# A one-core transformer kernel: earlier fills, padded mask rows and scalar-engine query copies in the setup; another order of gates and experts, other ranks and norms in the feed-forward

## The chip, the cores and the metric

The kernel runs on one core of one Trainium2 chip. The metric is device time in microseconds, the median of three runs; lower is better.

## The reference, cut to what matters

Four blocks are added to a residual of 1024 rows of 128. The change acts on the start of the first (projections, mask) and on the second (norms, gates, experts), and in small on the last (the ranks of its gates).

```python
x = x + L0_xattn(LN(x), ctx, mask)   # 16 heads of 8; q, k, v projections; softmax over 6404 keys
x = x + L0_ffn(LN(x))                # below
x = x + L1_xattn(LN(x), LN(ctx))     # 16 heads of 64; scores clipped at +-11
x = x + L1_ffn(LN(x))                # 8 experts, top 2 by softmax weight

def L0_ffn(x):                       # 16 experts, top 4
    xn = x * rsqrt(mean(x * x) + 1e-5) * norm_scale
    logits = xn @ wg + bg
    vals, idx = top_k(logits, 4); gates = softmax(vals)
    h = einsum('th,ehd->etd', xn, w1) + b1
    a = minimum(h[..., ::2], 7.0); b = clip(h[..., 1::2], -7.0, 7.0)
    s = a * sigmoid(1.702 * a) * (b + 1.0)
    y = einsum('eti,eih->eth', s, w2) + b2
    return einsum('eth,te->th', y, gate_full)
```

## The kernel before

All engines run their own program, held together by semaphores; products that need more than half precision are done as three half-precision products of high and low parts. In the setup VectorE prepares masks and weights, copies and splits the queries of four head groups, takes bounds that decide between two forms of the first attention (here the windowed one, over 1664 keys), and then the keys of 16 chunks are projected, with the mask as a fourth product per chunk. The feed-forward norms twice, transposes, makes the logits, ranks them pairwise on VectorE, makes the gates, transposes them, adds the gated bias product, and then goes through 16 experts; each has two blocks of products (up and down), two reads of them by ScalarE, two steps of VectorE and eight gated adds. One pair of PSUM banks groups (S) holds the up products of one expert, so the next waits until ScalarE has read it. Two norms follow, and the second attention, which fills the time from about 609 us to about 2035 us.

Of the kernel before, what the change touches and what calls it, by code (L numbers as in the profile page):

```python
# [24 lines left out]
P = 128  # L25
# [85 lines left out]
def build(nc, x, ctx, ctx_t, mask, consts, mask_sel, w0, b0, bv0, norm_scale, wg0, bg0, ew0, b2,  # L111
          ln1, w1, wo, bo, wg1, we1, out):
    with ExitStack() as stack:
# [44 lines left out]
        wmask_rows = r.take(WCOLS + WCOLS % 2, F16)[0:WROWS, 0:WCOLS]  # L158
        wsel = r.take(WC * P, F16)[0:WROWS, :]
# [16 lines left out]
        r = Region(arena, v0_at)  # L176
# [4 lines left out]
        assert r.at <= v0_at + KT4 * H * (VW0 + 1) // 2  # L181
# [43 lines left out]
        bos = r.take(D)  # L225
        assert r.at <= W1_AT
# [73 lines left out]
        rec1 = r.take(2 * QT)  # L300
        nbias = r.take(2 * EWBUF).rearrange("p (b n) -> p b n", b=EWBUF)
# [28 lines left out]
        raw_zeroed = sem("raw_zeroed")  # L330
        dve_step = sem("dve_step")
# [8 lines left out]
        cT_hi_ready = sem("cT_hi_ready")  # L340
        crow_ready = sem("crow_ready")
# [193 lines left out]
        @block.gpsimd  # L535
        def _(pool):
            steps = [0]

            def step(ins):

                steps[0] += 1
                ins.then_inc(pool_step, 1)
                pool.wait_ge(pool_step, steps[0])

            nc.gpsimd.memset(c_raw[:, KT - 1:KT4, :], 0.0).then_inc(raw_zeroed, 1)
            pool.wait_ge(w0_split, 2)
            step(nc.gpsimd.memset(wv, 0.0))
            nc.gpsimd.memset(wv[:, :, :, W0:W0 + 1], 1.0).then_inc(wv_const, 1)
            for c in range(KC):
                n = slice(512 * c, 512 * (c + 1))  # L550
                pool.wait_ge(yf_ready, c + 1)
                nc.gpsimd.tensor_copy(cn_hi[:, n], yf[:, c % 2, :]).then_inc(cn_hi_ready, 1)
                pool.wait_ge(cn_hi_ready, c + 1)
                nc.gpsimd.tensor_tensor(cn_lo[:, n], yf[:, c % 2, :], cn_hi[:, n], ALU.subtract).then_inc(cn_done, 1)

            for e in range(E0):
                pool.wait_ge(ld_ew[e % EWBUF], 16 * (e // EWBUF + 1))
                nc.gpsimd.tensor_scalar(nbias[:, e % EWBUF, :], ewb[:, e % EWBUF, 3 * P:3 * P + 2], -1.0, LIMIT,
                                        ALU.mult, ALU.add).then_inc(nb_ready, 1)
# [6 lines left out]
        def _(act):  # L566
# [32 lines left out]
            for g in range(QUADS):  # L599
                act.wait_ge(q0_psum, g + 1)  # L600
                if g >= 2:
                    act.wait_ge(q0_done, g - 1)
                nc.scalar.activation(probs[:, g % 2, :], S[:, g % 2, :], ACT.Identity, bias=qkcol[:, g:g + 1],
                                     scale=SA / (SA * SW * math.sqrt(W0))).then_inc(q0_f, 1)
# [137 lines left out]
            def gates():  # L742
                act.wait_ge(ld_w1, 48)
                nc.scalar.activation(w1_hi, w1f, ACT.Copy, scale=SW).then_inc(w1_hi_ready, 1)
                act.wait_ge(gmax_done, 1)
                nc.scalar.activation(gate[:, :, :], lg[:, :, :], ACT.Exp).then_inc(gexp_done, 1)
                act.wait_ge(gateT_ready, 1)
                nc.scalar.activation(gT, T4[0:E0, 2:4, :].rearrange("p b n -> p (b n)"), ACT.Copy, scale=-1.0)\
                    .then_inc(gateT_copied, 1)
                nc.scalar.preload_act_table(ACT.Sigmoid)  # L750

            expert_act(0, gates)
            for e in range(1, E0):
                expert_act(e)
# [63 lines left out]
        def _(pe):  # L818
# [46 lines left out]
            def window0():  # L865

                pe.wait_ge(w0_split, 2)
                pe.wait_ge(cT_hi_ready, 2)
# [102 lines left out]
            def attention0(C0, NC):  # L971
# [6 lines left out]
                pe.wait_ge(cT_hi_ready, 4)  # L978
# [118 lines left out]
            def expert_y(e):  # L1097
                pe.wait_ge(s_ready, e + 1)
                if e:
                    pe.wait_ge(y_added, e)  # L1100
# [5 lines left out]

            expert_h(0)

            pe.wait_ge(gates_ready, 1)
            for t in range(QT):  # L1110
                last = nc.tensor.transpose(T4[0:E0, 2 + t // 4, (t % 4) * P:(t % 4 + 1) * P], gate[:, t, :], ident)
            last.then_inc(gateT_ready, 1)
            pe.wait_ge(gateT_copied, 1)
            for t in range(QT):
                last = nc.tensor.matmul(T4[:, t // 4, (t % 4) * P:(t % 4 + 1) * P], gT[:, t * P:(t + 1) * P], b2s,
                                        start=True, stop=True)
            last.then_inc(b2_ready, 1)
            for e in range(E0):
# [116 lines left out]
        def _(dve):  # L1235
# [66 lines left out]
            dve.wait_ge(ld_mask, 112)  # L1302
            nc.vector.tensor_scalar(mask_rows, mask_i, -MASKED, MASKED, ALU.mult, ALU.add)
            step(nc.vector.tensor_scalar(wmask_rows, wmask_i, -MASKED, MASKED, ALU.mult, ALU.add))
            nc.vector.tensor_copy(msel, msel_f)
            nc.vector.tensor_copy(wsel, wsel_f).then_inc(w0_split, 1)
            step(nc.vector.memset(bounds, -3.0e38))
            step(nc.vector.tensor_reduce(bounds[0:WROWS, 0:1], wmask_rows, AX.X, ALU.max))
# [4 lines left out]
            for g in range(QUADS):  # L1313
                dve.wait_ge(q0_f, g + 1)
                if g:
                    dve.wait_ge(q0_done, g)
                step(nc.vector.tensor_copy(qs[:, g, :], probs[:, g % 2, :]))
# [6 lines left out]
            dve.wait_ge(ld_ctx_t, 16)  # L1324
# [5 lines left out]
                .then_inc(bounds_ready, 1)  # L1330
            dve.wait_ge(boundsT_ready, 1)
# [21 lines left out]
            def window0():  # L1353

                dve.wait_ge(cT_hi_ready, 1)
                n = slice(W0KEY, SK)
                nc.vector.scalar_tensor_tensor(out=cT_lo[:, n], in0=cT[:, n], scalar=SA, in1=cT_hi[:, n],
                                               op0=ALU.mult, op1=ALU.subtract).then_inc(cT_hi_ready, 1)
                dve.wait_ge(ld_ctx, 32)
                for g in range(QUADS):  # L1360
                    for c in range(WC):
                        n = WC * g + c
                        k = wks[:, g, WCK * c:WCK * (c + 1)]
                        for t in range(KT4 * n // (WC * QUADS), KT4 * (n + 1) // (WC * QUADS)):
                            last = nc.vector.bn_stats(cbn[:, t, :], c_raw[:, t, :])
# [50 lines left out]
            def attention0(C0, NC):  # L1416

                dve.wait_ge(ld_ctx, 32)
                for t in range(KT4):
# [3 lines left out]
                for g in range(QUADS):  # L1423
                    for j in range(4):
# [7 lines left out]
                                               op0=ALU.mult, op1=ALU.subtract).then_inc(cT_hi_ready, 1)  # L1432
                dve.wait_ge(cT_hi_ready, 4)
# [133 lines left out]

            layer_norm(xres, xhat)
            row_stats(xhat)
            step(finish_stats(bst, stat[:, 0:QT], xmean, xvar))  # L1570
            step(nc.vector.tensor_tensor(xmean, xmean, xmean, ALU.mult))
            rsqrt_var(nc.vector.tensor_tensor(xvar, xvar, xmean, ALU.add), xstd, xrstd)
            dve.wait_ge(ld_ffn0, 64)
            for t in range(QT):
                last = nc.vector.scalar_tensor_tensor(out=xn[:, t, :], in0=xhat[:, t, :], scalar=xrstd[:, t:t + 1],
# [4 lines left out]
            def ranks(src, n, rk, buf, k):  # L1580


                gt = buf[:, 0:QT * n * n].rearrange("p (t e f) -> p t e f", e=n, f=n)
                eq = buf[:, QT * n * n:2 * QT * n * n].rearrange("p (t e f) -> p t e f", e=n, f=n)
                tri = cst[:, C_TRI:C_TRI + E0 * E0].rearrange("p (e f) -> p e f", e=E0)[:, 0:n, 0:n]
                for t in range(QT):
                    of = src[:, t, :].unsqueeze(1).to_broadcast([P, n, n])
                    to = src[:, t, :].unsqueeze(2).to_broadcast([P, n, n])
                    nc.vector.tensor_tensor(gt[:, t, :, :], of, to, ALU.is_gt)
                    last = nc.vector.tensor_tensor(eq[:, t, :, :], of, to, ALU.is_equal)  # L1590
                step(last)
                for t in range(QT):
                    last = nc.vector.tensor_tensor(eq[:, t, :, :], eq[:, t, :, :], tri, ALU.mult)
                step(last)
                step(nc.vector.tensor_tensor(gt, gt, eq, ALU.add))
                step(nc.vector.tensor_reduce(rk, gt, AX.X, ALU.add))
                step(nc.vector.tensor_scalar(rk, rk, k - 0.5, None, ALU.is_lt))

# [3 lines left out]
            ranks(lg, E0, rank, fab[:, 3 * SQ:7 * SQ], TOP0)  # L1602
            step(nc.vector.tensor_reduce(gmax, lg[:, :, :], AX.X, ALU.max))
            nc.vector.tensor_tensor(lg[:, :, :], lg[:, :, :], gmax.unsqueeze(2).to_broadcast([P, QT, E0]),
                                    ALU.subtract).then_inc(gmax_done, 1)
            dve.wait_ge(gexp_done, 1)
# [21 lines left out]
            def expert_add(e):  # L1628
                dve.wait_ge(y_ready, e + 1)
                dve.wait_ge(y_added, e + 1)  # L1630
# [8 lines left out]
            dve.wait_ge(b2_ready, 1)  # L1639
            nc.vector.tensor_tensor(xres[:, :, :], xres[:, :, :], y8, ALU.add).then_inc(y_added, 1)  # L1640
            for e in range(E0):
                if e + 1 < E0:
                    expert_s(e + 1)
                if e == 1:
                    dve.wait_ge(w1_hi_ready, 1)
                    nc.vector.scalar_tensor_tensor(out=w1_lo, in0=w1f, scalar=SW, in1=w1_hi, op0=ALU.mult,
                                                   op1=ALU.subtract).then_inc(w1_split, 1)
                expert_add(e)
            dve.wait_ge(y_added, E0 + 1)

            layer_norm(xres, xhat)
            layer_norm(xhat, xn, hat_ready)
            dve.wait_ge(hat_ready, 3)
            dve.wait_ge(hatT_ready, 3)
# [85 lines left out]
            for passes in range(2):  # L1740
# [7 lines left out]
                if passes == 0:  # L1748
                    ranks(gate1, E1, rank1, probs[:, 0, :], TOP1)
# [105 lines left out]
```

## Time and profile before

| | before |
|---|---|
| median of three runs | 2089.94 us (2088.45 to 2094.43) |
| profiled execution | 2090.28 us, span 2088.5 us |
| PE busy | 1859.6 us (89%) |
| DVE busy | 1813.1 us (87%) |
| ACT busy | 1627.0 us (78%) |
| granted TensorE clock, mean | 0.957 of full speed |
| granted clock, 54 to 80 us (key projections) | 0.50 |
| granted clock, 482 to 500 us (gates to second expert) | 0.67 |
| granted clock, 520 to 590 us (experts) | 0.98 |

The profile is one execution on the chip, its times in microseconds from the start of the span. PE is TensorE, DVE VectorE, ACT ScalarE, POOL GpSimd. Busy time is that in which an engine works on an instruction; the chain is the work that ended last, followed back from the end, each piece with its start, its length, its engine, what it wrote and its line (xN joins N instructions).

### The profile page before, as it was taken

The page shows a single profiled execution, that of the slowest core. Times are in us where ns is not written, and L with a number is a line of the kernel's source. Part 1 is how long each engine was busy: PE and PEld are TensorE (multiplying, and loading weights), DVE is VectorE, ACT ScalarE, POOL GpSimd, SP SyncE. Part 2 cuts the span into 40 slices and gives each one's busy share as a digit, 9 for nine tenths or more (in the row PEclk, how much of TensorE's full clock was granted, in tenths as well). Part 3 has the DMA queues.
Part 4 walks back from the last instruction along what each step waited for, and adds up shares of the span by engine and source line. Part 5 has one row for each costly group of instructions (what it writes and reads, how often), then busy time and mean ns, then how long its engine had stood idle before and what let it go on. Part 6 is the DMA issues. An engine that isn't in the chain of part 4 may idle for free.

```text
span 2088.5 us, 62943 instructions
## 1 busy us (share of the span) xinstructions
PE 1859.6 (89%) x28767; PEld 1097.7 (53%) x28767; DVE 1813.1 (87%) x1870; ACT 1627.0 (78%) x1679; POOL 33.5 (2%) x49
## 2 busy tenths in 40 slices
PE   2878888857959999999999999999999999999985
PEld 0322222224545666666666666666666666666663
DVE  7888888636779999989999999998999999999966
ACT  1756666645649999989899998898999989899960
POOL 1120000000000000000000000000000000000000
PEclk7689999978979999999999999999999999999997
DMA  4000000020100000000000000000000000000000
GB/s 158 1 1 1 1 1 1 1 49 15 52 1 2 3 3 3 3 2 2 3 3 3 3 3 2 3 3 2 3 3 2 3 2 3 3 3 3 3 2 11
DMA packets 12554, 18.80 MB, mean 9 GB/s; under 512 B 5362, under 2 KB 10004, under 8 KB 12156
## 3 DMA queue, kind: packets, MB, share of 16 engines
q1 hardware_dynamic: 11736, 13.89, 2.2%
q8 instruction: 229, 3.75, 0.7%
q10 hardware_dynamic: 548, 0.83, 0.1%
q14 instruction: 41, 0.34, 0.1%
HBM read 14.19 MB, written 0.52 MB: 7 GB/s over the span
## 4 chain that ended last, share of the span: by engine, by line
PE 62%; DVE 23%; ACT 10%; issue 4%; DMA 1%; ACTq 0%; POOL 0%; DVEq 0%; POOLq 0%
PE S L1163 20%; PE A L1180 8%; PE A L1184 7%; PE A L1182 7%; PE A L907 4%; DVE probs L1384 4%; PE A L943 4%; DVE xhat L1699 4%; DVE arena L1696 4%; ACT arena L792 3%; ACT arena L797 3%; DVE arena L1679 2%; DVE arena L1691 2%; PE S L1093 1%; PE A L1137 1%
## 5 line engine op out<-in xcount | busy, mean ns | idle before, releaser
L1163 PE MATMUL S<-arena 64*128 64x512 f16 x4896 | 600.9, 378 | 2.4 <-DVE arena L1679 1.4
L1696 DVE SCALAR_TENSOR_TENSOR arena<-arena 128x2048 f16<-128x2048 f32 x204 | 467.6, 2292 | 78.8 <-ACT arena L797 78.5
L1180 PEld LDWEIGHTS A<-arena 128*128 128x128 bf16 x4896 | 443.0, 98 | 140.2 <-issue 89.2
L1180 PE MATMUL A<-arena 128*128 128x65 f16 x4896 | 479.5, 193 | 9.7 <-DVE xhat L1699 6.4
L1182 PE MATMUL A<-arena 128*128 128x64 f16 x4896 | 476.6, 192 | 0.0
L792 ACT ACTIVATE arena<-S 128x1024 f32<-128x1024 f32 x408 | 396.4, 1025 | 92.0 <-PE S L1163 91.9
L1182 PEld LDWEIGHTS A<-arena 128*128 128x128 bf16 x4896 | 447.7, 98 | 0.0
L797 ACT ACTIVATE arena<-arena 128x2048 f32<-128x2048 f32 x204 | 390.1, 1912 | 6.5
L1163 PEld LDWEIGHTS S<-arena 64*128 64x128 f16 x4896 | 200.1, 94 | 268.7 <-issue 43.7
L1184 PE MATMUL A<-arena 128*128 128x65 f16 x3264 | 317.1, 194 | 0.0
L1184 PE MATMUL A<-arena,xhat 128*128 128x65 f16 x3264 | 317.0, 194 | 0.0
L1184 PEld LDWEIGHTS A<-arena 128*128 128x128 f16 x3264 | 298.2, 97 | 0.0
L1184 PEld LDWEIGHTS A<-arena,xhat 128*128 128x128 f16 x3264 | 298.2, 97 | 0.0
L639 ACT ACTIVATE arena<-S 128x1024 f32<-128x1024 f32 x208 | 200.6, 1022 | 110.7 <-PE S L930 110.7
L1384 DVE TENSOR_REDUCE probs<-A 128x2 f32<-128x832 f32 (+1 forms) x312 | 246.7, 821 | 36.0 <-PE A L907 29.2
L1699 DVE TENSOR_TENSOR xhat<-probs 128x2048 f16<-128x2048 f32 x102 | 233.8, 2293 | 3.5
L1699 DVE TENSOR_TENSOR xhat<-arena 128x2048 f16<-128x2048 f32 x102 | 233.8, 2292 | 3.5
L794 ACT ACTIVATE probs<-S 128x1024 f32<-128x1024 f32 x204 | 196.8, 1020 | 1.7 <-PE S L1163 1.7
L794 ACT ACTIVATE arena<-S 128x1024 f32<-128x1024 f32 x204 | 196.8, 1020 | 0.0
L1180 PEld LDWEIGHTS A<-arena,probs 128*128 128x128 bf16 x1632 | 147.7, 98 | 48.4 <-DVE xhat L1699 30.6
L907 PE MATMUL A<-arena 128*128 128x416 f16 x480 | 136.6, 358 | 35.8 <-DVE probs L1384 32.9
L1180 PE MATMUL A<-arena,probs 128*128 128x65 f16 x1632 | 159.8, 193 | 4.5 <-DVE xhat L1699 3.8
(236 smaller groups left out, 2436.3 us busy)
## 6 DMA issues: line engine op xcount, KB each, us to landing
arena<-in_ctx_t SPq DMA_DIRECT2D x1, 3328.0 KB, 13.5
arena<-in_ew SPq DMA_DIRECT2D x16, 193.0 KB, 2.4
arena<-in_w SPq DMA_DIRECT2D x1, 1024.0 KB, 8.1
probs<-in_w ACTq DMA_DIRECT2D x1, 576.0 KB, 5.0
xres<-in_x SPq DMA_DIRECT2D x1, 512.0 KB, 5.8
arena<-in_w SPq DMA_DIRECT2D x1, 512.0 KB, 8.4
arena<-in_wo SPq DMA_DIRECT2D x1, 512.0 KB, 3.8
arena<-in_we SPq DMA_DIRECT2D x1, 512.0 KB, 4.6
```

The lines of the kernel that those rows point to most:

```text
L639: nc.scalar.activation(wp[:, k % PBUF, :], S[:, half, :], ACT.Exp, scale=1.0 / SCORE)\
L792: nc.scalar.activation(dst, S[:, half, :], ACT.Relu, bias=CLIP, scale=-scale).then_inc(s_read, 1)
L794: nc.scalar.activation(dst, S[:, half, :], ACT.Exp, bias=SHIFT1, scale=scale).then_inc(s_read, 1)
L797: nc.scalar.activation(probs1[g % PROBS], probs1[g % PROBS], ACT.Exp, bias=CLIP + SHIFT1, scale=-1.0).then_inc(relu_exp, 1)
L907: last = nc.tensor.matmul(o[:, i - at, 0:WCK], wqz[:, n // 2 % QZ, j, P * q:P * (q + 1)], wks[:, n // 2, WCK * kc:WCK * (kc + 1)], start=T ...
L1163: last = nc.tensor.matmul(S4[:, 2 * half + a, :], k[rows, keys], q[rows, p % 2, n], start=(i == 0), stop=(i == 2))
L1180: nc.tensor.matmul(o, p_hi, v1[:, t, a, D1:VW], start=(t == 0 and q % 3 == 0 and a == 0), stop=False, skip_group_check=True)
L1182: nc.tensor.matmul(o[:, 0:D1], p_hi, v1[:, t, a, 0:D1], start=False, stop=False, skip_group_check=True)
L1184: last = nc.tensor.matmul(o, plow1[g % 2][:, at:at + P], v1[:, t, a, D1:VW], start=False, stop=(t == KT - 1), skip_group_check=True)
L1384: nc.vector.tensor_reduce(wmp[:, n % 2, at:at + banks], src, AX.X, ALU.max).then_inc(ring_free, 1)
L1696: nc.vector.scalar_tensor_tensor(out=plow1[g % 2], in0=w, scalar=EXP_LO, in1=hi, op0=ALU.max, op1=ALU.subtract).then_inc(low_done, 1)
L1699: nc.vector.tensor_tensor(plow1[g % 2], w, hi, ALU.subtract).then_inc(low_done, 1)
```

## The change

In the setup GpSimd fills the mask rows, the mask selector and the value tiles at its start and waits for nothing; the staging buffers of the mask move so that this is allowed. The mask product contracts over 128 rows, zeros below the 14 real ones. ScalarE writes each query group twice, so VectorE's copy is dropped. The low half of the context, for the window, is made before the bounds, and four row statistics run behind the transposes of the bounds. In the feed-forward the second norm's deviation is computed from the first's, the ranks use one comparison in bf16 with sums by halving, the gates' exponential runs ahead of the experts, two experts' up products and one's down products come ahead of the gate transposes, the bias product comes after the third expert's up products, and the split of the second attention's weights is spread out: its high part after the fourth expert, its low part after the last norm. The norms ahead of the second attention are merged into one. New semaphores, and the same edits in the branch that is not taken here, are left out below.

```diff
@@ -173,12 +173,12 @@
 
         yf = arena[:, xT_at:xT_at + SQ].rearrange("p (b n) -> p b n", b=2)
 
-        r = Region(arena, v0_at)
+        r = Region(arena, qz_at)
         mask_i = r.take(512, I32)[0:KC, :]
         msel_f = r.take(KC * P)[0:KC, :]
         wmask_i = r.take(WCOLS, I32)[0:WROWS, :]
         wsel_f = r.take(WC * P)[0:WROWS, :]
-        assert r.at <= v0_at + KT4 * H * (VW0 + 1) // 2
+        assert r.at <= qz_at + (H - QUADS) * SQ // 2
 
         r = Region(arena)
         probs0 = [probs[:, 0, :], probs[:, 1, :], r.take(SQ), r.take(SQ)]
...
@@ -223,6 +223,8 @@
         wg0s = r.take(E0)
         bg0s = r.take(E0)
         bos = r.take(D)
+        pairs0 = r.take(QT * E0 * E0, BF16)
+        halves0 = r.take(QT * E0 * E0, BF16)
...
@@ -298,6 +300,8 @@
         decide = r.take(8)
         window = r.take(1, I32)
         rec1 = r.take(2 * QT)
+        tri16 = r.take(E0 * E0, BF16).rearrange("p (e f) -> p e f", e=E0)
+        tri_col = r.take(E0)
...
@@ -543,7 +549,8 @@
                 pool.wait_ge(pool_step, steps[0])
 
             nc.gpsimd.memset(c_raw[:, KT - 1:KT4, :], 0.0).then_inc(raw_zeroed, 1)
-            pool.wait_ge(w0_split, 2)
+            nc.gpsimd.memset(wmask_rows, 0.0)
+            nc.gpsimd.memset(wsel, 0.0).then_inc(pads_zeroed, 1)
             step(nc.gpsimd.memset(wv, 0.0))
             nc.gpsimd.memset(wv[:, :, :, W0:W0 + 1], 1.0).then_inc(wv_const, 1)
...
@@ -600,8 +607,10 @@
                 act.wait_ge(q0_psum, g + 1)
                 if g >= 2:
                     act.wait_ge(q0_done, g - 1)
-                nc.scalar.activation(probs[:, g % 2, :], S[:, g % 2, :], ACT.Identity, bias=qkcol[:, g:g + 1],
-                                     scale=SA / (SA * SW * math.sqrt(W0))).then_inc(q0_f, 1)
+                for dst in (probs[:, g % 2, :], qs[:, g, :]):
+                    last = nc.scalar.activation(dst, S[:, g % 2, :], ACT.Identity, bias=qkcol[:, g:g + 1],
+                                                scale=SA / (SA * SW * math.sqrt(W0)))
+                last.then_inc(q0_f, 1)
                 if g == 1:
                     act.wait_ge(ld_ctx_t, 16)
...
@@ -739,19 +748,20 @@
                 act.wait_ge(h_read, e + 1)
                 nc.scalar.activation(fb[j], fb[j], ACT.Relu, bias=2 * LIMIT, scale=-1.0).then_inc(b_ready, 1)
 
-            def gates():
-                act.wait_ge(ld_w1, 48)
-                nc.scalar.activation(w1_hi, w1f, ACT.Copy, scale=SW).then_inc(w1_hi_ready, 1)
-                act.wait_ge(gmax_done, 1)
-                nc.scalar.activation(gate[:, :, :], lg[:, :, :], ACT.Exp).then_inc(gexp_done, 1)
+            def copy_gates():
                 act.wait_ge(gateT_ready, 1)
-                nc.scalar.activation(gT, T4[0:E0, 2:4, :].rearrange("p b n -> p (b n)"), ACT.Copy, scale=-1.0)\
+                nc.scalar.activation(gT, T4[0:E0, 0:2, :].rearrange("p b n -> p (b n)"), ACT.Copy, scale=-1.0)\
                     .then_inc(gateT_copied, 1)
-                nc.scalar.preload_act_table(ACT.Sigmoid)
-
-            expert_act(0, gates)
-            for e in range(1, E0):
-                expert_act(e)
+
+            nc.scalar.preload_act_table(ACT.Exp)
+            act.wait_ge(gmax_done, 1)
+            nc.scalar.activation(gate[:, :, :], gate[:, :, :], ACT.Exp).then_inc(gexp_done, 1)
+            nc.scalar.preload_act_table(ACT.Sigmoid)
+            for e in range(E0):
+                expert_act(e, copy_gates if e == 1 else None)
+                if e == 3:
+                    act.wait_ge(ld_w1, 48)
+                    nc.scalar.activation(w1_hi, w1f, ACT.Copy, scale=SW).then_inc(w1_hi_ready, 1)
             act_sqrt(act, 5, xstd, xvar)
             act_sqrt(act, 6, xstd, xvar)
             act.wait_ge(hatT_ready, 3)
...
@@ -865,7 +875,7 @@
             def window0():
 
                 pe.wait_ge(w0_split, 2)
-                pe.wait_ge(cT_hi_ready, 2)
+                pe.wait_ge(cT_lo_ready, 1)
                 for g in range(QUADS):
...
@@ -1097,25 +1107,31 @@
             def expert_y(e):
                 pe.wait_ge(s_ready, e + 1)
                 if e:
-                    pe.wait_ge(y_added, e)
+                    pe.wait_ge(y_added, max(e, 2))
                 for t in range(QT):
                     o = T4[:, 2 * ((e + 1) % 2) + t // 4, (t % 4) * P:(t % 4 + 1) * P]
                     last = nc.tensor.matmul(o, fs[e % 2][:, t * P:(t + 1) * P], ewb[:, e % EWBUF, 2 * P:3 * P],
                                             start=True, stop=True)
                 last.then_inc(y_ready, 1)
 
+            def bias_product():
+                pe.wait_ge(gateT_copied, 1)
+                for t in range(QT):
+                    last = nc.tensor.matmul(T4[:, t // 4, (t % 4) * P:(t % 4 + 1) * P], gT[:, t * P:(t + 1) * P], b2s,
+                                            start=True, stop=True)
+                last.then_inc(b2_ready, 1)
+
             expert_h(0)
-
+            expert_h(1)
+            expert_y(0)
             pe.wait_ge(gates_ready, 1)
             for t in range(QT):
-                last = nc.tensor.transpose(T4[0:E0, 2 + t // 4, (t % 4) * P:(t % 4 + 1) * P], gate[:, t, :], ident)
+                last = nc.tensor.transpose(T4[0:E0, t // 4, (t % 4) * P:(t % 4 + 1) * P], gate[:, t, :], ident)
             last.then_inc(gateT_ready, 1)
-            pe.wait_ge(gateT_copied, 1)
-            for t in range(QT):
-                last = nc.tensor.matmul(T4[:, t // 4, (t % 4) * P:(t % 4 + 1) * P], gT[:, t * P:(t + 1) * P], b2s,
-                                        start=True, stop=True)
-            last.then_inc(b2_ready, 1)
-            for e in range(E0):
+            expert_h(2)
+            bias_product()
+            expert_y(1)
+            for e in range(2, E0):
                 if e + 1 < E0:
                     expert_h(e + 1)
                 expert_y(e)
...
@@ -1300,34 +1316,39 @@
                                            op1=ALU.subtract).then_inc(hatT_copied, 1)
 
             dve.wait_ge(ld_mask, 112)
+            dve.wait_ge(pads_zeroed, 1)
             nc.vector.tensor_scalar(mask_rows, mask_i, -MASKED, MASKED, ALU.mult, ALU.add)
-            step(nc.vector.tensor_scalar(wmask_rows, wmask_i, -MASKED, MASKED, ALU.mult, ALU.add))
+            step(nc.vector.tensor_scalar(wmask_rows[0:WROWS, 0:WCOLS], wmask_i, -MASKED, MASKED, ALU.mult, ALU.add))
             nc.vector.tensor_copy(msel, msel_f)
-            nc.vector.tensor_copy(wsel, wsel_f).then_inc(w0_split, 1)
+            nc.vector.tensor_copy(wsel[0:WROWS, :], wsel_f).then_inc(w0_split, 1)
             step(nc.vector.memset(bounds, -3.0e38))
-            step(nc.vector.tensor_reduce(bounds[0:WROWS, 0:1], wmask_rows, AX.X, ALU.max))
+            step(nc.vector.tensor_reduce(bounds[0:WROWS, 0:1], wmask_rows[0:WROWS, 0:WCOLS], AX.X, ALU.max))
             nc.vector.tensor_reduce(bounds[:, 2:3], b0s[:, QUADS:2 * QUADS], AX.X, ALU.max, apply_absolute_value=True)
             dve.sem_inc(k0_done, 4)
             dve.sem_inc(v0_done, 4)
 
             for g in range(QUADS):
                 dve.wait_ge(q0_f, g + 1)
-                if g:
-                    dve.wait_ge(q0_done, g)
-                step(nc.vector.tensor_copy(qs[:, g, :], probs[:, g % 2, :]))
                 step(nc.vector.scalar_tensor_tensor(out=qs[:, g, :], in0=qs[:, g, :], scalar=cst[:, C_NLOW_Q:C_NLOW_Q + 1],
                                                     in1=probs[:, g % 2, :], op0=ALU.mult, op1=ALU.add))
                 nc.vector.tensor_reduce(qbound[:, g:g + 1], qs[:, g, :], AX.X, ALU.max, apply_absolute_value=True)\
                     .then_inc(q0_done, 1)
 
 
-            dve.wait_ge(ld_ctx_t, 16)
+            dve.wait_ge(cT_hi_ready, 1)
+            n = slice(W0KEY, SK)
+            nc.vector.scalar_tensor_tensor(out=cT_lo[:, n], in0=cT[:, n], scalar=SA, in1=cT_hi[:, n],
+                                           op0=ALU.mult, op1=ALU.subtract).then_inc(cT_lo_ready, 1)
             step(nc.vector.tensor_reduce(cmax, cT, AX.X, ALU.max, apply_absolute_value=True))
             step(nc.vector.tensor_tensor(bounds[:, 1:2], wmax, cmax, ALU.mult))
             dve.wait_ge(q0_done, QUADS)
             step(nc.vector.tensor_reduce(decide[:, 0:1], qbound, AX.X, ALU.max))
             nc.vector.tensor_scalar(bounds[:, 3:4], decide[:, 0:1], cst[:, C_VROW:C_VROW + 1], None, ALU.mult)\
                 .then_inc(bounds_ready, 1)
+            STATS_AT = [4] + [12 + 40 * i // (WC * QUADS - 1) for i in range(WC * QUADS)]
+            dve.wait_ge(ld_ctx, 32)
+            for t in range(STATS_AT[0]):
+                nc.vector.bn_stats(cbn[:, t, :], c_raw[:, t, :])
             dve.wait_ge(boundsT_ready, 1)
             for j, (start, end, op) in enumerate(((WC, WROWS, ALU.max), (0, WC, ALU.max),
                                                   (P, 2 * P, ALU.add), (2 * P, 3 * P, ALU.max),
@@ -1352,17 +1373,12 @@
 
             def window0():
 
-                dve.wait_ge(cT_hi_ready, 1)
-                n = slice(W0KEY, SK)
-                nc.vector.scalar_tensor_tensor(out=cT_lo[:, n], in0=cT[:, n], scalar=SA, in1=cT_hi[:, n],
-                                               op0=ALU.mult, op1=ALU.subtract).then_inc(cT_hi_ready, 1)
-                dve.wait_ge(ld_ctx, 32)
                 for g in range(QUADS):
                     for c in range(WC):
                         n = WC * g + c
                         k = wks[:, g, WCK * c:WCK * (c + 1)]
-                        for t in range(KT4 * n // (WC * QUADS), KT4 * (n + 1) // (WC * QUADS)):
-                            last = nc.vector.bn_stats(cbn[:, t, :], c_raw[:, t, :])
+                        for t in range(STATS_AT[n], STATS_AT[n + 1]):
+                            nc.vector.bn_stats(cbn[:, t, :], c_raw[:, t, :])
                         dve.wait_ge(wk_f, n + 1)
                         nc.vector.scalar_tensor_tensor(out=k, in0=k, scalar=cst[:, C_NLOW_K:C_NLOW_K + 1],
                                                        in1=wkf[:, n % 4, :], op0=ALU.mult, op1=ALU.add).then_inc(wk_done, 1)
...
@@ -1565,44 +1580,60 @@
                 .then_inc(attn0_done, 1)
             dve.wait_ge(attn0_done, 1)
 
+            def second_norm():
+
+                step(nc.vector.tensor_tensor(xvar, xrstd, xrstd, ALU.mult))
+                rsqrt_var(nc.vector.tensor_scalar(xvar, xvar, -EPS, 1.0 + EPS, ALU.mult, ALU.add), xstd, xvar)
+
             layer_norm(xres, xhat)
-            row_stats(xhat)
-            step(finish_stats(bst, stat[:, 0:QT], xmean, xvar))
-            step(nc.vector.tensor_tensor(xmean, xmean, xmean, ALU.mult))
-            rsqrt_var(nc.vector.tensor_tensor(xvar, xvar, xmean, ALU.add), xstd, xrstd)
+            second_norm()
+            nc.vector.tensor_copy(tri16, cst[:, C_TRI:C_TRI + E0 * E0].rearrange("p (e f) -> p e f", e=E0))
+            nc.vector.tensor_reduce(tri_col, cst[:, C_TRI:C_TRI + E0 * E0].rearrange("p (e f) -> p f e", e=E0), AX.X,
+                                    ALU.add)
             dve.wait_ge(ld_ffn0, 64)
             for t in range(QT):
-                last = nc.vector.scalar_tensor_tensor(out=xn[:, t, :], in0=xhat[:, t, :], scalar=xrstd[:, t:t + 1],
+                last = nc.vector.scalar_tensor_tensor(out=xn[:, t, :], in0=xhat[:, t, :], scalar=xvar[:, t:t + 1],
                                                       in1=nscale, op0=ALU.mult, op1=ALU.mult)
             last.then_inc(hat_ready, 1)
             step(nc.vector.tensor_tensor(xres[:, :, :], xres[:, :, :], xhat[:, :, :], ALU.add))
 
-            def ranks(src, n, rk, buf, k):
-
-
-                gt = buf[:, 0:QT * n * n].rearrange("p (t e f) -> p t e f", e=n, f=n)
-                eq = buf[:, QT * n * n:2 * QT * n * n].rearrange("p (t e f) -> p t e f", e=n, f=n)
-                tri = cst[:, C_TRI:C_TRI + E0 * E0].rearrange("p (e f) -> p e f", e=E0)[:, 0:n, 0:n]
+            def ranks(src, n, rk, k):
+
+
+                tri = tri16[:, 0:n, 0:n]
+                ge = pairs0[:, 0:QT * n * n].rearrange("p (t e f) -> p t e f", e=n, f=n)
+                other = halves0[:, 0:QT * n * n].rearrange("p (t e f) -> p t e f", e=n, f=n)
                 for t in range(QT):
-                    of = src[:, t, :].unsqueeze(1).to_broadcast([P, n, n])
-                    to = src[:, t, :].unsqueeze(2).to_broadcast([P, n, n])
-                    nc.vector.tensor_tensor(gt[:, t, :, :], of, to, ALU.is_gt)
-                    last = nc.vector.tensor_tensor(eq[:, t, :, :], of, to, ALU.is_equal)
+                    last = nc.vector.tensor_tensor(ge[:, t, :, :], src[:, t, :].unsqueeze(1).to_broadcast([P, n, n]),
+                                                   src[:, t, :].unsqueeze(2).to_broadcast([P, n, n]), ALU.is_ge)
                 step(last)
-                for t in range(QT):
-                    last = nc.vector.tensor_tensor(eq[:, t, :, :], eq[:, t, :, :], tri, ALU.mult)
-                step(last)
-                step(nc.vector.tensor_tensor(gt, gt, eq, ALU.add))
-                step(nc.vector.tensor_reduce(rk, gt, AX.X, ALU.add))
+                step(nc.vector.tensor_tensor(ge, ge, tri.unsqueeze(1).to_broadcast([P, QT, n, n]), ALU.mult))
+                h = n // 2
+                step(nc.vector.tensor_tensor(other[:, :, 0:h, :], ge[:, :, 0:h, :], ge[:, :, h:n, :], ALU.add))
+                while h > 1:
+                    h //= 2
+                    step(nc.vector.tensor_tensor(other[:, :, 0:h, :], other[:, :, 0:h, :], other[:, :, h:2 * h, :],
+                                                 ALU.add))
+                h = n
+                while h > 2:
+                    h //= 2
+                    step(nc.vector.tensor_tensor(ge[:, :, :, 0:h], ge[:, :, :, 0:h], ge[:, :, :, h:2 * h], ALU.add))
+                step(nc.vector.tensor_tensor(rk, ge[:, :, :, 0], ge[:, :, :, 1], ALU.add))
+                step(nc.vector.tensor_tensor(rk, rk, other[:, :, 0, :], ALU.subtract))
+                step(nc.vector.tensor_tensor(rk, rk, tri_cols(n).unsqueeze(1).to_broadcast([P, QT, n]), ALU.add))
                 step(nc.vector.tensor_scalar(rk, rk, k - 0.5, None, ALU.is_lt))
+
+            def tri_cols(n):
+
+                return tri_col[:, E0 - n:E0]
 
             dve.wait_ge(logits_ready, 1)
             step(nc.vector.tensor_tensor(lg[:, :, :], T4[:, 2, 0:QT * E0].rearrange("p (t e) -> p t e", e=E0),
                                          bg0s.unsqueeze(1).to_broadcast([P, QT, E0]), ALU.add))
-            ranks(lg, E0, rank, fab[:, 3 * SQ:7 * SQ], TOP0)
             step(nc.vector.tensor_reduce(gmax, lg[:, :, :], AX.X, ALU.max))
-            nc.vector.tensor_tensor(lg[:, :, :], lg[:, :, :], gmax.unsqueeze(2).to_broadcast([P, QT, E0]),
+            nc.vector.tensor_tensor(gate[:, :, :], lg[:, :, :], gmax.unsqueeze(2).to_broadcast([P, QT, E0]),
                                     ALU.subtract).then_inc(gmax_done, 1)
+            ranks(lg, E0, rank, TOP0)
             dve.wait_ge(gexp_done, 1)
             step(nc.vector.tensor_tensor(gate[:, :, :], gate[:, :, :], rank[:, :, :], ALU.mult))
             step(nc.vector.tensor_reduce(gsum, gate[:, :, :], AX.X, ALU.add))
...
@@ -1627,7 +1658,8 @@
 
             def expert_add(e):
                 dve.wait_ge(y_ready, e + 1)
-                dve.wait_ge(y_added, e + 1)
+                if e:
+                    dve.wait_ge(y_added, e + 1)
                 y = T4[:, 2 * ((e + 1) % 2):2 * ((e + 1) % 2) + 2, :].rearrange("p b (t d) -> p (b t) d", d=D)
                 for t in range(QT):
                     last = nc.vector.scalar_tensor_tensor(out=xres[:, t, :], in0=y[:, t, :],
...
@@ -1636,22 +1668,27 @@
                 last.then_inc(y_added, 1)
 
             expert_s(0)
-            dve.wait_ge(b2_ready, 1)
-            nc.vector.tensor_tensor(xres[:, :, :], xres[:, :, :], y8, ALU.add).then_inc(y_added, 1)
             for e in range(E0):
                 if e + 1 < E0:
                     expert_s(e + 1)
-                if e == 1:
-                    dve.wait_ge(w1_hi_ready, 1)
-                    nc.vector.scalar_tensor_tensor(out=w1_lo, in0=w1f, scalar=SW, in1=w1_hi, op0=ALU.mult,
-                                                   op1=ALU.subtract).then_inc(w1_split, 1)
                 expert_add(e)
+                if e == 0:
+                    dve.wait_ge(b2_ready, 1)
+                    dve.wait_ge(y_added, 1)
+                    nc.vector.tensor_tensor(xres[:, :, :], xres[:, :, :], y8, ALU.add).then_inc(y_added, 1)
             dve.wait_ge(y_added, E0 + 1)
 
-            layer_norm(xres, xhat)
-            layer_norm(xhat, xn, hat_ready)
-            dve.wait_ge(hat_ready, 3)
-            dve.wait_ge(hatT_ready, 3)
+            row_stats(xres)
+            rsqrt_var(finish_stats(bst, stat[:, 0:QT], xmean, xvar), xstd, xrstd)
+            second_norm()
+            step(nc.vector.tensor_tensor(xrstd, xrstd, xvar, ALU.mult))
+            for t in range(QT):
+                last = nc.vector.tensor_scalar(xn[:, t, :], xres[:, t, :], xmean[:, t:t + 1], xrstd[:, t:t + 1],
+                                               ALU.subtract, ALU.mult)
+            last.then_inc(hat_ready, 1)
+            dve.wait_ge(w1_hi_ready, 1)
+            nc.vector.scalar_tensor_tensor(out=w1_lo, in0=w1f, scalar=SW, in1=w1_hi, op0=ALU.mult,
+                                           op1=ALU.subtract).then_inc(w1_split, 1)
             step(nc.vector.memset(v1[:, KT - 1, :, :], 0.0))
             nc.vector.memset(v1[:, 0:KT - 1, :, 2 * D1:VW], 1.0)
             nc.vector.memset(v1[0:LAST, KT - 1, :, 2 * D1:VW], 1.0).then_inc(v1_const, 1)
...
@@ -1746,7 +1783,7 @@
                 step(nc.vector.tensor_tensor(gate1[:, :, :], gate1[:, :, :],
                                              grec.unsqueeze(2).to_broadcast([P, QT, E1]), ALU.mult))
                 if passes == 0:
-                    ranks(gate1, E1, rank1, probs[:, 0, :], TOP1)
+                    ranks(gate1, E1, rank1, TOP1)
                     step(nc.vector.tensor_tensor(gate1[:, :, :], gate1[:, :, :], rank1[:, :, :], ALU.mult))
             for t2 in range(0, QT, 2):
                 dve.wait_ge(ex1_ready, t2 + 2)
```

## Rows read from the trace of the kernel before

**Rows 1.** The chain, 0 to 75 us: start, length, engine, written tile, line.

```profile
22.19 5.32 DVE arena L1317
...
30.19 0.70 DVE arena L1317
...
54.71 0.35 PE S L878
55.05 0.35 PE S L879
55.40 0.46 PE S L880
```

**Rows 2.** Groups by line, 0 to 140 us: count, busy, mean ns, idle before.

```profile
L547 POOL MEMSET arena<- 128x6656 f32 x1 | 5.7, 5650 | 20.3 <-DVE arena L1306 20.3
```

**Rows 3.** The chain, 450 to 760 us, columns as in rows 1.

```profile
488.34 6.46 PE S L1093 x8
...
597.34 1.66 DVE small L1259 x8
```

More of the change, by code:

```diff
@@ L157, in build @@
         mask_rows = r.take(512, F16)[0:KC, :]
-        wmask_rows = r.take(WCOLS + WCOLS % 2, F16)[0:WROWS, 0:WCOLS]
-        wsel = r.take(WC * P, F16)[0:WROWS, :]
+        wmask_rows = r.take(WCOLS + WCOLS % 2, F16)
+        wsel = r.take(WC * P, F16)
         qz_at = r.at
@@ L330, in build @@
         raw_zeroed = sem("raw_zeroed")
+        pads_zeroed = sem("pads_zeroed")
         dve_step = sem("dve_step")
@@ L340, in build @@
         cT_hi_ready = sem("cT_hi_ready")
+        cT_lo_ready = sem("cT_lo_ready")
         crow_ready = sem("crow_ready")
@@ L977, in attention0 @@
                 pe.wait_ge(w0_split, 2)
-                pe.wait_ge(cT_hi_ready, 4)
+                pe.wait_ge(cT_lo_ready, 2)
                 with pe.Fori(0, NC) as c:
@@ L1416, in attention0 @@
             def attention0(C0, NC):
-                dve.wait_ge(ld_ctx, 32)
-                for t in range(KT4):
+                for t in range(STATS_AT[0], KT4):
                     last = nc.vector.bn_stats(cbn[:, t, :], c_raw[:, t, :])
@@ L1431, in attention0 @@
                 nc.vector.scalar_tensor_tensor(out=cT_lo[:, n], in0=cT[:, n], scalar=SA, in1=cT_hi[:, n],
-                                               op0=ALU.mult, op1=ALU.subtract).then_inc(cT_hi_ready, 1)
-                dve.wait_ge(cT_hi_ready, 4)
+                                               op0=ALU.mult, op1=ALU.subtract).then_inc(cT_lo_ready, 1)
+                dve.wait_ge(cT_lo_ready, 2)
                 dve.wait_ge(tr_done, KC)
```

## The prediction

> Both attentions are left alone, and they fill most of the span; the change acts on serial stretches around them, where one engine's order of work sets the time. I go through these by the chain.
>
> Setup. The chain runs on VectorE through the four query groups. The first copy takes 5.32 us because GpSimd fills 5.65 us at the same moment; the others take 0.70 us [rows 1, 2]. With the fills done early and the copies on the scalar engine, whose activation of that size takes about 1.1 us and hides behind VectorE's remaining 2.5 us per group, 5.32 + 3 x 0.70 = 7.4 us go. Moving the low split of the context ahead of the decision is neutral: 1.9 us earlier, 1.9 us fewer later. In the key projections TensorE is the limit, at half clock, and the 14-row mask product takes 0.46 us, as does the one after it, where the others take 0.35 us [rows 1]. Full rows should give back up to 0.22 us x 16 = 3.5 us; VectorE's own 1.4 us per chunk leaves about 2.5 us of it. Setup: -10 us.
>
> Feed-forward. The algebraic second norm drops row statistics of 1.66 us and some small steps, about -2.3 us before the logits and -4.7 us after the experts [rows 3]. The low split of the weights moved there costs about +1 us. Ranks take 13 us before and about 10 us after, but the larger gain is order: the second expert's first products now start at 488.34 us, 22.7 us after the logits, and take 6.46 us [rows 3]. By following the waits I put the third after that 30 us behind the logits; in the steady beat of 6.0 us this is 8 us earlier than now. The scalar engine's weight copy inside the loop gives back about 1 us. Feed-forward: -14 us. The last ranks give about 1 us.
>
> Sum: 2089.9 - 10 - 14 - 1 = 2065 us.
>
> The strongest way to end slower: the trimmed pauses alter TensorE's granted clock so that it sags a little in the long second attention, where 1% of some 1400 us is 14 us; 3% there would give about 2105 us.
>
> I predict 2066 us, between 2058 and 2076 us, with chances 0.95 for faster, 0.03 for the same and 0.02 for slower.

## The result and the profile after

The median of four runs fell from 2089.7 us (2088.45 to 2094.43) to 2061.73 us (2058.7 to 2063.45), 28.0 us less; ratio 0.9863, 95% interval 0.9847 to 0.9879. The profiled execution after the change is the quickest of its four, 2058.7 us with a span of 2056.4 us, so the 32.1 us between the two spans are some 4 us more than the medians give.

A stage here is a stretch of the chain between two events that both kernels have. Cut at the same events, the spans differ so:

| stretch | before, us | after, us | difference |
|---|---|---|---|
| start to first key product | 54.20 | 47.31 | -6.9 |
| key stage, up to the fill behind the last key split | 27.76 | 20.38 | -7.4 |
| from there to the end of the first attention | 361.88 | 361.68 | -0.2 |
| norms and transposes, to the first step on the logits | 21.78 | 19.15 | -2.6 |
| logits to the end of the last gated add | 125.74 | 117.04 | -8.7 |
| norms and transposes, to the first product of the second attention's projections | 17.35 | 13.03 | -4.3 |
| projections and second attention | 1435.92 | 1433.79 | -2.1 |
| the rest | 43.87 | 44.02 | +0.2 |

The events of before that set the two stretches in which most is gained:

```profile
54.20 0.51 PE S L877
...
79.50 0.47 PE S L880
...
81.96 0.50 DVE probs L1370
...
465.62 0.30 DVE small L1600
...
591.36 1.66 DVE small L1259 x8
```

The 2.1 us of the second attention belong to the execution and not to the change: in the four other traces below that have the new code around it, the same stretch took 1435.7 to 1436.5 us.

The chain after the change, 0 to 130 us (start, length, what), with the lines that answer to [rows 1]:

```profile
24.95 0.61 ACT arena L616
25.57 0.74 issue
26.30 1.13 ACT probs L611
27.43 1.01 ACT arena L611
...
28.47 1.30 DVE arena L1332
...
33.46 1.80 DVE arena L1340
35.26 7.01 DVE small L1342
...
47.31 0.50 PE S L887
47.81 0.35 PE S L888
48.16 0.35 PE S L889
48.50 0.35 PE S L890
48.85 0.35 PE S L887
...
67.69 0.50 DVE probs L1386
```

The copies are gone from VectorE. It now waits for ScalarE's second write twice, 1.46 us ahead of the first query group, whose split starts at 22.98 us, and 0.51 us ahead of the third, and the mask product (L890) takes 0.35 us like the others. The fill that answers to [rows 2] has the same length and runs at the start (timeline after the change):

```profile
1.88 5.65 POOL L554 MEMSET arena<- 128x6656 f32 x1
```

The larger surprise is the clock. Windows of the key stage before (columns: window, its length, busy time and count of PE, PEld, DVE, ACT, POOL, then granted clock, DMA share, GB/s):

```profile
54.00:62.00 8.00, 7.80 (x20) 1.90 (x20) 4.71 (x18) 4.43 (x8) 0.00 (x0) 0.50 0.00 0
62.00:70.00 8.00, 8.00 (x21) 1.89 (x20) 6.37 (x22) 5.53 (x10) 0.00 (x0) 0.50 0.01 2
70.00:80.00 10.00, 10.00 (x27) 2.38 (x27) 8.00 (x26) 6.65 (x13) 0.00 (x0) 0.50 0.00 1
```

and after:

```profile
47.00:50.00 3.00, 2.69 (x8) 1.17 (x9) 1.65 (x8) 1.10 (x2) 0.00 (x0) 0.50 0.00 0
50.00:55.00 5.00, 5.00 (x23) 2.48 (x22) 4.49 (x15) 4.45 (x9) 0.00 (x0) 0.77 0.00 0
55.00:60.00 5.00, 4.64 (x24) 1.91 (x23) 5.00 (x17) 5.00 (x11) 0.00 (x0) 1.00 0.02 5
60.00:67.00 7.00, 4.16 (x34) 2.54 (x33) 7.00 (x26) 6.86 (x18) 0.00 (x0) 0.92 0.00 0
```

Before, TensorE was busy all through and never left half speed; after, it is at full speed from 55 us, and from then on VectorE, busy 5.00 of 5.00 us and then 7.00 of 7.00 us, is the limit. The 0.92 of the last window is full speed up to 65 us and 0.50 from 66 us, behind three microseconds (63 to 66 us) in which TensorE was busy for only 0.42 us.

In the feed-forward the chain after the change shows what answers to [rows 3]. Up products are the first block of an expert's products, down products the second:

```profile
448.52 0.30 DVE small L1631
...
462.00 3.61 PE A L1113 x16
465.61 0.87 PE A L1129 x8
466.48 2.00 PE S L1103 x5
...
474.54 2.86 PE A L1113 x16
...
485.75 2.65 ACT arena L764
...
565.56 1.66 DVE small L1275 x8
...
572.59 3.27 DVE arena L1690
```

The third expert's up products (L1103) start 18 us behind the logits; before, the second's started 22.7 us behind them. The gate transposes (L1129) take 0.87 us on the chain. ScalarE's copy of the weights (L764) stands in the loop at 485.75 us, and VectorE's low split of them (L1690) behind the last norm, where one set of row statistics (L1275) is left. The ranks, on the chain before and after, took 13.2 us (465.95 to 479.13 us) and take 8.7 us (449.46 to 458.15 us).

### The profile page after: what moved, and what is told of

Same layout as the page of the kernel before. It is cut to its first block, busy times and chain, and to the rows that moved or that the text cites. A ratio compares the mean times of both kernels' runs of the same rounds, so it can differ in the third digit from the quotient of the medians.

```text
span 2056.4 us, 62891 instructions
## 1 busy us (share of the span) xinstructions
PE 1843.0 (90%) x28767; PEld 1095.6 (53%) x28767; DVE 1791.5 (87%) x1815; ACT 1628.3 (79%) x1683; POOL 34.2 (2%) x51
## 4 chain that ended last, share of the span: by engine, by line
PE 61%; DVE 23%; ACT 10%; issue 4%; DMA 1%; ACTq 0%; POOL 0%; POOLq 0%; DVEq 0%
PE S L1179 20%; PE A L1196 9%; PE A L1200 7%; PE A L1198 7%; PE A L917 4%; DVE probs L1400 4%; PE A L953 4%; DVE xhat L1736 4%; DVE arena L1733 4%; ACT arena L802 3%; ACT arena L807 3%; DVE arena L1716 2%; DVE arena L1728 2%; PE S L1103 1%; PE A L1153 1%
## 5 line engine op out<-in xcount | busy, mean ns | idle before, releaser
L802 ACT ACTIVATE arena<-S 128x1024 f32<-128x1024 f32 x408 | 396.2, 1024 | 92.7 <-PE S L1179 92.6
```

The lines of the kernel that those rows point to most:

```text
L802: nc.scalar.activation(dst, S[:, half, :], ACT.Relu, bias=CLIP, scale=-scale).then_inc(s_read, 1)
```

## Experiments

All kernels were measured beside the kernel before; its median in these comparisons was 2090.22 us, and 2089.74 us beside the last one.

### rows14: only the mask product back to 14 rows

```diff
-nc.tensor.matmul(o, wsel[:, P * c:P * (c + 1)], wmask_rows[:, 0:WCK], ...)
+nc.tensor.matmul(o, wsel[0:WROWS, P * c:P * (c + 1)], wmask_rows[0:WROWS, 0:WCK], ...)
```

> The changed kernel with only the mask product of the key projections contracting over the 14 real rows again. [...] Theory 2, the order: what let the clock rise and the stage shrink is the earlier start of TensorE's work relative to the reads, with the row statistics spread otherwise. Then the clock still rises, only the 0.11 us extra of the two products at a change of rows comes back, and the stage takes at most 22 us, near 2063 us.

2067.64 us (ratio 0.9894, interval 0.9877 to 0.991), 5.9 us above the changed kernel. The key stage runs from 47.18 to 74.94 us, 27.76 us: to the hundredth that of before. Its windows:

```profile
47.00:55.00 8.00, 7.82 (x20) 1.90 (x20) 5.34 (x20) 4.43 (x8) 0.00 (x0) 0.50 0.00 0
55.00:60.00 5.00, 5.00 (x13) 1.13 (x12) 3.71 (x12) 3.32 (x6) 0.00 (x0) 0.50 0.00 0
...
70.00:75.00 5.00, 5.00 (x27) 2.50 (x26) 3.54 (x12) 3.91 (x11) 0.00 (x0) 0.50 0.00 0
```

TensorE is busy without a gap from its first key product on (27.70 of 27.70 us from 47.20 to 74.90 us) and stays at half speed, 0.50 granted. Theory 2, which had the clock rise, falls. Its rival, that the 14-row product itself holds the clock down, holds: that product alone was changed.

### pads_alone: the kernel before with only the rows padded

```diff
-        wmask_rows = r.take(WCOLS + WCOLS % 2, F16)[0:WROWS, 0:WCOLS]
-        wsel = r.take(WC * P, F16)[0:WROWS, :]
+        wmask_rows = r.take(WCOLS + WCOLS % 2, F16)
+        wsel = r.take(WC * P, F16)
...
+            nc.gpsimd.memset(wmask_rows, 0.0)
+            nc.gpsimd.memset(wsel, 0.0).then_inc(pads_zeroed, 1)
             pool.wait_ge(w0_split, 2)
...
+            dve.wait_ge(pads_zeroed, 1)
...
-            nc.vector.tensor_copy(wsel, wsel_f).then_inc(w0_split, 1)
+            nc.vector.tensor_copy(wsel[0:WROWS, :], wsel_f).then_inc(w0_split, 1)
```

> The kernel before with only the mask rows and selector padded to 128 rows of zeros, filled by GpSimd at its start. Theory 1, the clock: the padding is enough by itself, the clock rises within some 5 us of the first key product, the stage of 27.6 us falls to about 21 us, kernel near 2083 us. Theory 2, the order: the clock stays at 0.50 and the stage loses only 16 x 0.22 = 3.5 us, kernel near 2086 us.

2084.38 us (ratio 0.9971, interval 0.9961 to 0.9982), 5.8 us less than before. Key stage 54.18 to 76.16 us, 21.98 us. Its windows:

```profile
54.00:62.00 8.00, 7.82 (x29) 3.65 (x30) 5.43 (x20) 5.40 (x11) 0.00 (x0) 0.64 0.00 0
62.00:67.00 5.00, 4.70 (x25) 1.90 (x22) 5.00 (x20) 5.00 (x12) 0.00 (x0) 1.00 0.02 3
```

The padding is enough by itself for the clock to rise: 0.50 granted up to 58 us, 1.00 from 60 us. The 1.6 us left to the 20.38 us of the changed kernel fit VectorE's row statistics: between its third and its last key split the chain has 43 of them here (59.67 to 75.43 us) and 35 in the changed kernel (52.80 to 66.96 us), and 8 of 0.2 us each are 1.6 us. The other eight run ahead there, while VectorE waits. Moving them alone was not tried.

### late_fill: GpSimd's fill back behind the mask casts

```diff
+            pool.wait_ge(w0_split, 2)
             step(nc.gpsimd.memset(wv, 0.0))
```

> The changed kernel with GpSimd's 5.65 us fill of the value tiles put back behind the mask casts, where it ran before. Theory A, the fill itself: it slows whatever VectorE does beside it, so the query stretch loses about 4 to 5 us again, near 2066 us. Theory B, the pair: only a fast copy such as the one that took 5.32 us instead of 0.70 us is held back; the split of 1.28 us and the bound of 1.22 us are not, and with the copies on ScalarE the late fill costs nothing: split and bound keep their times and the kernel stays within 1 us of the changed one.

2060.98 us (ratio 0.986, interval 0.9844 to 0.9876), no slower than the changed kernel. Before, the fill began at 21.30 us, 0.89 us ahead of the copy that took 5.32 us:

```profile
21.30 5.65 POOL L547 MEMSET arena<- 128x6656 f32 x1 [20.26 <-DVE arena L1306]
```

That copy ended at 27.51 us, 0.56 us behind the fill's end. With the late fill of this run, split and bound (L1333, L1335) run beside it and keep their lengths:

```profile
21.30 5.65 POOL L555 MEMSET arena<- 128x6656 f32 x1 [19.36 <-DVE arena L1324]
...
23.54 1.29 DVE L1333 SCALAR_TENSOR_TENSOR arena<-arena,cst,probs 128x1024 f16<-128x1024 f16 x1 [1.41 <-ACT arena L612]
24.86 1.22 DVE L1335 TENSOR_REDUCE small<-arena 128x1 f32<-128x1024 f16 x1
```

Theory A falls: the fill did not slow these. In this trace the first key product starts at 48.42 us, 1.1 us later than in the changed kernel's, but from earlier causes: the first query product starts 0.57 us later (18.61 against 18.04 us), and the query products keep the pace of 0.43 us until 24.5 us, where they reach 0.21 us at 21.7 us in the other trace.

### vector_copies: the query copies back on VectorE, fills early

```diff
-                for dst in (probs[:, g % 2, :], qs[:, g, :]):
-                    last = nc.scalar.activation(dst, S[:, g % 2, :], ...)
-                last.then_inc(q0_f, 1)
+                nc.scalar.activation(probs[:, g % 2, :], S[:, g % 2, :], ...).then_inc(q0_f, 1)
...
+                if g:
+                    dve.wait_ge(q0_done, g)
+                step(nc.vector.tensor_copy(qs[:, g, :], probs[:, g % 2, :]))
```

> The changed kernel with the query copies back on VectorE (ScalarE writes each group once), the fills staying at GpSimd's start. Theory B, the pair: a fast copy is slow only beside the fill, so all four copies take about 0.70 us, the query stretch costs about 4 x 3.32 = 13.3 us of VectorE instead of the 18.0 us of before, and against the changed kernel, which is paced there by ScalarE's two writes, only about 2 us are lost: near 2064 us. Theory C, the copies as such: the place of the copy on VectorE is what cost the time, so the first copy stays far above 0.70 us without the fill beside it, and the kernel loses 5 us or more, 2067 us or above.

2061.86 us (ratio 0.9863, interval 0.9846 to 0.9879). In its chain the first copy takes 0.71 us and the first key product starts at 49.48 us:

```profile
22.23 0.71 DVE arena L1332
22.96 1.30 DVE arena L1333
...
49.48 0.51 PE S L885
```

Theory B holds and C falls. The early fill alone, without ScalarE's copies, brings 4.7 us of the 6.9 us (54.20 to 49.48 us); ScalarE's copies bring the other 2.2 us in the trace, which the medians of four runs do not tell from nothing.

### gates_first: the old order of TensorE in the feed-forward

```diff
             expert_h(0)
-            expert_h(1)
-            expert_y(0)
             pe.wait_ge(gates_ready, 1)
             ...
             last.then_inc(gateT_ready, 1)
-            expert_h(2)
             bias_product()
+            expert_h(1)
+            expert_y(0)
+            expert_h(2)
             expert_y(1)
...
-                expert_act(e, copy_gates if e == 1 else None)
+                expert_act(e, copy_gates if e == 0 else None)
```

> The changed kernel with the old order on TensorE: first expert's up products, gate transposes, bias product, and only then the second expert's up products; ScalarE copies the transposed gates in the first expert. Norms, ranks and the place of the weight splits stay new. Theory O, the order brings most of the 8.7 us that the stretch from logits to the last gated add lost: gates come 11 us after the logits, the transposes, copy and bias product take about 7 us more, and the second up products start at about 18 us and are cold, so the stretch grows by 4 to 6 us, near 2067 us. Theory R, the shorter ranks and the weight copies moved out of the gap bring it: the stretch grows by less than 2 us.

2067.56 us (ratio 0.9896, interval 0.988 to 0.9913), 5.8 us above the changed kernel. Its chain:

```profile
448.96 0.30 DVE small L1631
...
460.03 1.89 PE A L1127 x8
461.95 1.02 ACT arena L753
463.01 3.78 PE A L1120 x16
466.79 5.51 PE S L1103 x8
...
573.46 1.65 DVE small L1275 x8
```

Logits to last gated add take 573.46 - 448.96 = 124.5 us, against 117.04 us changed and 125.74 us before: 7.5 us more in the trace, 5.8 us in the medians. Theory O holds, in the trace with somewhat more than it asked for, and theory R falls. The 1.2 us that are left to before do not measure the ranks: with the old code the same stretch took 125.04 us in another trace, with the new order 115.99 us in another. And the run leaves VectorE's new order, in which the bias is added behind the first expert; TensorE waited 3.2 us for that at 481.50 us (2.6 us in the changed kernel). So it shows what taking the order back costs, not what the order alone would have brought in the kernel before.

## Why the prediction was right, and where it was not

It forecast 2066 us, between 2058 and 2076, from a setup shorter by 10 us, a feed-forward shorter by 14 us and a tail shorter by 1 us. Measured: 2061.73 us, 28.0 us less than before. The time lies in the range because the range reached 8 us below the forecast; the mechanism of the key stage was missed, and that stage alone gave 4.9 us more than forecast in the trace. The sum has loose ends of its own: the feed-forward terms that it names add up to 13 us and not 14, the total is 2065 us and the forecast 2066, and 3% of 1400 us on top of it are 2107 us, not 2105.

**Main cause.** The time went from two serial places, in about equal parts, with both attentions unchanged: 14.3 us in the setup, where GpSimd's fill had run beside VectorE's first query copy and 14-row products had held TensorE's granted clock at 0.50 (first key product 54.20 to 47.31 us, key stage 27.76 to 20.38 us), and 15.6 us in the feed-forward and its norms, where TensorE had stood idle behind the gates and one set of row statistics fell away twice (2.6, 8.7 and 4.3 us), as the two traces have it; the medians give 28.0 us for the 29.9. The two largest parts that were taken out alone are the order of the first experts and gates (with TensorE's old order put back the kernel took 2067.56 us, 5.8 us more) and the mask rows padded with zeros, which let TensorE's granted clock rise from 0.50 to 1.00 (with the mask product back at 14 rows it took 2067.64 us, 5.9 us more).

**Query groups: -7.4 us forecast, -6.9 us measured.** The prediction said that VectorE's first copy took 5.32 us instead of 0.70 us because of GpSimd's 5.65 us fill beside it. With the copies left on VectorE and only the fills early, the first copy took 0.71 us and the kernel 2061.86 us; with the fill late and the copies on ScalarE, the kernel took 2060.98 us, the same as changed. So it takes the pair, and removing either half is enough for its 4.6 us. The copy of 5.32 us began 0.89 us into the fill and ended 0.56 us behind it; by what the two hold each other up no run shows. The split and the bound took 1.29 and 1.22 us whether the fill ran beside them or not. The 0.5 us missing from the forecast fit ScalarE, which did not hide wholly behind VectorE: it has two writes of about 1.1 us per group and a 1.6 us copy of the context between, and VectorE waited for it 1.46 us ahead of the first group and 0.51 us ahead of the third.

**Key stage: -2.5 us forecast, -7.4 us measured. This is the step that failed.** The prediction took TensorE's half speed there as given, counted only the 0.11 us that each of the two products at a change of rows lost, and let VectorE's 1.4 us per chunk cap that. But the 14-row product was also what kept the clock down: with it the granted clock stood at 0.50 through 26 us in which TensorE was busy 25.80 us, and with full rows it was 1.00 eight microseconds into the stage. With 14 rows put back into the changed kernel the stage took 27.76 us again at 0.50; with full rows alone in the kernel before it took 21.98 us, and the kernel 2084.38 us against 2090.22 us. VectorE's cap was too high as well: its splits followed each other every 1.21 us with full rows alone, and every 1.09 us in the changed kernel, where eight of the 0.2 us row statistics had moved ahead of them; that is the other 1.6 us of the stage. In the changed kernel, with full rows, the clock stood at 0.50 up to 52 us and at 1.00 from 53 us to 65 us. With 14-row products among the full ones it did not rise in 26 us in which the profile shows TensorE busy throughout; why the rows act on the clock no run shows.

**Norms: -2.3 and -4.7 us forecast, with +1 us for the low split; -2.6 and -4.3 us measured.** The small steps were costed rightly from their rows. The low split took 3.27 us behind the last norm, almost all of it beside the transposes and ScalarE's copy, so from the last norm to the second attention's first product the chain grew by 0.6 us only (5.4 to 6.0 us).

**Gates and experts: -7 us forecast (8 us for the order, 1 us back for the weight copy), -8.7 us measured.** Following the waits was right: it put one expert's up products 30 us behind the logits, 8 us earlier than before. That fits the fourth expert's, which began 28.7 us behind them (477.17 us), and 37.6 us before (503.17 us). With TensorE's old order put back, the second expert's up products began 17.8 us behind the logits, against 7.5 us, and took 5.51 us at a granted clock of 0.66, and the stretch was 7.5 us longer in the trace. The weight copy of 2.65 us within the loop gave back 0.5 us: one beat of 6.55 us among those of 6.02 us. The ranks shrank by 4.5 us, not by 3, and stand on the chain before and after; what they brought alone no run shows.

**Last ranks: -1 us forecast, -1 us measured, like with like.** They shrank from 5.15 to 4.15 us. The tail as a whole is 0.2 us longer between the two traces, because in the one after the change the granted clock fell to 0.50 from 2039 to 2042 us, eight products took 5.41 us in place of 3.70 us, and VectorE waited for them. That dip comes with the execution, not with the change: the trace of the old kernel with padded rows has it too. Tails with it took 45.0 us with the old ranks and 44.0 to 44.1 us with the new; tails without it took 43.9 us with the old and 42.8 us with the new.

**The way to end slower** was a lower clock in the second attention. From 650 to 2000 us the granted clock was 1.00 before and after.

## What to carry to other kernels

Where the granted clock is low although TensorE is busy, look at the rows of each product before taking the clock as given: here a short contraction among full ones held all of them at half speed (0.50 granted for 26 us), and the products with zero rows took no longer than the others, 0.35 us. When one instruction takes many times what its equals take, look at what ran beside it; here moving either of the two was enough. In a serial stretch with one engine in program order, first put work that is already free to run ahead of the wait, and shorten the waited-for work second. Here taking the order back cost 7.5 us in the trace and 5.8 us in the medians; with the old order, shorter ranks and all the rest left the stretch at 124.5 us against 125.7 us, a difference that two traces of one kernel's code can show as well.

## What the runs showed of the hardware

Sixteen 14-row products among 48 full ones kept the granted clock at 0.50 for 26 us of unbroken work; each also took 0.46 us where 0.35 us is the pace at that clock, as did the product behind it. With zeros below the 14 rows both effects were gone (0.35 us each, and 1.00 granted within eight microseconds). With the clock up, TensorE was no longer what the stage waited for: with the padding alone it was busy only 6.11 of 9.00 us from 67 to 76 us, at a mean granted clock of 0.86, and VectorE 8.98 of 9.00 us, which is why the stage lost 5.8 us of 27.8 and not half.

A VectorE copy of 128 x 1024 values from 32 to 16 bits, 0.70 us long, took 5.32 us when it began inside GpSimd's 5.65 us fill, and ended 0.56 us behind it; a split with two tensor inputs and a reduction kept their 1.29 and 1.22 us inside a fill of the same length.
